# Perceiver block on one core: eight first-layer units of expert 0 and the router's products move into the last part of the self-attention pipeline

### What does this kernel compute?

```python
def ffn(x, w1, b1, w2, b2, wr, br):          # x: 1024 x 256, w1: 4 x 256 x 1024, w2: 4 x 1024 x 256
    logits = x @ wr + br                      # 1024 x 4
    topk_vals, topk_idx = top_k(logits, 2)
    gates = softmax(topk_vals)
    h = gelu(einsum('nd,edh->enh', x, w1) + b1[:, None, :], approximate=False)
    y = einsum('enh,ehd->end', h, w2) + b2[:, None, :]
    c = einsum('eh,ehd->ed', gelu(b1), w2) + b2
    return einsum('nk,nkd->nd', gates, y[topk] - c[topk] + c.sum(axis=0))

x = x + cross_attention(ctx_1024, layernorm(x), mask)
x = x + self_attention(layernorm(x))          # per batch of 64 rows, 16 heads of 16, causal
x = x + ffn(layernorm(x))
```

### What does the change do?

Eight units of expert 0 (`f`, the rows 0 to 511) are computed in `block_2`, at eight fixed places of the steps 6 to 9, as soon as `xn2T` of tiles 0 to 3 is there. TensorE writes them to bank 1, which the y parts no longer use, and ScalarE adds the bias and keeps them in a new buffer `hid0` of 8 x 512 float32. Their Gelu is applied in `block_3`, from that buffer. The router's products become a part `e` of the pipeline for each tile: six matmuls with `xn2T` as weights and four columns of `wr` moving, straight into the logits' layout, so the transposes of `block_3` fall away. In `block_3` TensorE starts with unit 8 of expert 0; ScalarE does the gates' Exp first, then all Gelus of expert 0 in the order `GELUS`, then all its high parts. The places of the gates' transposes and sums on TensorE go from after units 6 and 7 to after units 12 and 13. The banks are allocated once for both blocks. The small weights are loaded at n == 5 and not at n == 9.

```diff
-HRING = 7
+HRING = 16
+LOGITS_AT = 288
-GATE_AT = (6, 7)
+GATE_AT = (12, 13)
+GELUS = (0, 8, 1, 2, 9, 3, 4, 10, 5, 6, 11, 7, 12, 13, 14, 15)
...
-                              ("y3", -2), ("c3", 1)):
+                              ("y3", -2), ("e", 3), ("c3", 1)):
                 if 0 <= s - lag < RT:
                     run(name, s - lag)
+                if (s, name) in HIDDEN_AT:
+                    run("f", HIDDEN_AT.index((s, name)))
+
+    HIDDEN_AT = ((6, "d2"), (7, "b2"), (7, "d2"), (8, "b2"), (8, "d2"), (9, "d3"), (9, "d1"), (9, "d2"))
...
+            if name == "f":          # ScalarE
+                act.wait_ge(W["h_full"], t + 1)
+                act.wait_ge(W["b_in"], 48)
+                act.activation(W["hid0"][:, t, :], bank[1][:, :], ACT.Identity, bias=E["b1"][:, 0, t:t + 1]).then_inc(W["h_raw"], 1)
...
+            if name == "e":          # TensorE
+                pe.wait_ge(S["xn2T_low"], t + 1)
+                pe.wait_ge(S["wr_low"], 1)
+                for k in range(KD):
+                    mm = split_pair(pe, bank[5][:, LOGITS_AT + E4 * t:LOGITS_AT + E4 * t + E4],
+                                    lambda q: xn2T[:, k, q, t * P:(t + 1) * P], lambda q: E["wr"][:, k, q, :],
+                                    k == 0, k == KD - 1)
+                mm.then_inc(W["logit_full"], 1)
+            if name == "f":
+                pe.wait_ge(W["w1_in"], 32)
+                pe.wait_ge(S["xn2T_low"], RT // 2)
+                if t == 0:
+                    pe.wait_ge(S["y_low"], 4 * RT)
+                else:
+                    pe.wait_ge(W["h_raw"], t)
+                for k in range(KD):
+                    mm = split_pair(pe, bank[1][:, :], lambda q: E["w1"][:, k, q, t * P:(t + 1) * P],
+                                    lambda q: xn2T[:, k, q, 0:512], k == 0, k == KD - 1)
+                mm.then_inc(W["h_full"], 1)
...
+            if e.off == 0:           # block_3, ScalarE
+                for m in GELUS:
+                    if m == 14:
+                        act.wait_ge(gateT_full, 1)
+                        act.activation(gate_rows[:, :], gate_bank[0:E4 * RT, 0:P], ACT.Copy).then_inc(gateT_out, 1)
                     gelu(m)
...
+                for m in range(2 * HT):
+                    high(m)
...
-        pe.wait_ge(wr_done, 1)       # block_3, TensorE
-        for side in range(2):
-            for k in range(KD):
-                mm = split_pair(pe, rT_bank[side][0:E4, :], lambda q: wr[:, k, q, :],
-                                lambda q: xn2T[:, k, q, HALF[side]], k == 0, k == KD - 1)
-            mm.then_inc(rT_full, 1)
-        for t in range(RT):
-            pe.wait_ge(rT_out, 1 + t // 4)
-            mm = pe.transpose(logit_bank[:, t * E4:(t + 1) * E4], rT[:, t * P:(t + 1) * P], ident[0:E4, 0:E4])
-        mm.then_inc(r_full, 1)
...
         def hidden(e, m):
             half, t = divmod(m, HT)
-            wait(pe, h_gelu, e, 16, m - 1)
+            if m >= 2 and (e.off > 0 or m >= HT + 2):
+                wait(pe, h_gelu, e, 16, gelus(e, m - 2))
...
-            for m in range(2 * HT):
+            for m in range(HT if e.off == 0 else 0, 2 * HT):
                 hidden(e, m)
```

More of the change, by code:

```diff
@@ L1028, in constants @@
     late_y = sb("late_y", [P, 4096], F32R)
+    with ExitStack() as same:
+        hid0 = same.enter_context(nc.sbuf_tensor("hid0", [P, HT, 512], F32))
+    wv = sb("wv", [P, KD, 2, INNER], F32R)
     return {"keyT": late[:, :].rearrange("p (k q n) -> p k q n", k=KD, q=2),
@@ L1038, in constants @@
             "o_home": late_y[:, :].rearrange("p (b k q n) -> p b k q n", b=2, k=KD, q=2),
-            "wv": sb("wv", [P, KD, 2, INNER], F32R),
+            "wv": wv, "hid0": hid0,
             "stage": sb("stage", [P, CH + 1, D], F32),
@@ L1053, in constants @@
             "b_in": ctx.enter_context(nc.semaphore("b_in")),
+            "h_full": ctx.enter_context(nc.semaphore("h_full")),
+            "h_raw": ctx.enter_context(nc.semaphore("h_raw")),
+            "logit_full": ctx.enter_context(nc.semaphore("logit_full")),
             "ident": ctx.enter_context(nc.sbuf_tensor("ident", [P, P], F32)),
@@ L1067, in shared, with block_2 @@
     }
-def block_2(nc, ins, o_scratch, w_scratch, x2, xn2T, E, W, ctx):
+def block_2(nc, ins, o_scratch, w_scratch, bank, x2, xn2T, E, W, ctx):
     def sb(name, shape, dt):
@@ L1107, in block_2 @@
     rstd = sb("rstd2", [P, 2, 2], F32)
-    bank = [ctx.enter_context(nc.psum_tensor(f"bank2_{n}", [P, 512], F32)) for n in range(8)]
     wout, wqk, xin = W["wout"], W["wqk"], W["stage"]
@@ L1173, in _ @@
             load_o(sp, units[n % ORING], o_scratch, n, o_in[n % ORING])
-            if n == 9:
+            if n == 5:
                 sp.dma_start(E["wrraw"][:, :, :], ins["wr"].rearrange("(k p) n -> p k n", p=P)).then_inc(W["r_in"], 16)
@@ L1229, in run @@
                                ).then_inc(S["attT_high"], 1)
+            if name == "f":
+                act.wait_ge(W["h_full"], t + 1)
+                act.wait_ge(W["b_in"], 48)
+                act.activation(W["hid0"][:, t, :], bank[1][:, :], ACT.Identity, bias=E["b1"][:, 0, t:t + 1]).then_inc(W["h_raw"], 1)
+            if (name, t) == ("d3", 0):
+                act.wait_ge(W["r_in"], 16)
+                act.activation(E["wr"][:, :, 0, :], E["wrraw"][:, :, :], ACT.Copy).then_inc(S["wr_high"], 1)
             if name == "d3":
@@ L1358, in run @@
                                   ).then_inc(S["xn2_done"], 1)
+            if (name, t) == ("d3", 0):
+                dve.wait_ge(S["wr_high"], 1)
+                dve.tensor_tensor(E["wr"][:, :, 1, :], E["wrraw"][:, :, :], E["wr"][:, :, 0, :].bitcast(F32), ALU.subtract
+                                  ).then_inc(S["wr_low"], 1)
             if name == "d3":
@@ L1490, in sem @@
         return ctx.enter_context(nc.semaphore(name))
-    w1, w2, b1, b2, br, wrraw = (E[name] for name in ("w1", "w2", "b1", "b2", "br", "wrraw"))
+    w1, w2, b1, b2, br = (E[name] for name in ("w1", "w2", "b1", "b2", "br"))
     gb = sb("gb", [P, E4, HT], F32)
-    hid = W["stage"][:, :, :].rearrange("p c d -> p (c d)").rearrange("p (r n) -> p r n", r=HRING)
+    own = sb("hid", [P, 1, 512], F32)
+    kept = W["stage"][:, :, :].rearrange("p c d -> p (c d)").rearrange("p (r n) -> p r n", r=7)
+    hid = [t[:, r, :] for t, n in ((W["hid0"], HT), (kept, 7), (own, 1)) for r in range(n)]
     hT = W["hT"] + [sb(f"hT{t}", [P, 2, ROWS], F32R) for t in range(HT - 5)]
@@ L1511, in block_3 @@
     gsum = sb("gsum", [P, RT, 1], F32)
[L1512 to L1520, removed]
+    hbank, ybank, rbank = bank[0:2], [bank[2:4], bank[4:6]], bank[6:8]
+    logit_bank, gate_bank = bank[5][:, LOGITS_AT:LOGITS_AT + RT * E4], bank[4]
+    b_in, w1_in, w2_in = W["b_in"], W["w1_in"], W["w2_in"]
     logit_done = sem("logit_done")
@@ L1530, in block_3 @@
     gb_done = sem("gb_done")
-    h_full = sem("h_full")
+    h_full = W["h_full"]
     h_gelu = sem("h_gelu")
@@ L1544, in block_3, with gelus @@
     HALF = [slice(half * 512, half * 512 + 512) for half in range(2)]
+    def gelus(e, m):
+        return (GELUS.index(m) if e.off == 0 else m) + 1
     block = ctx.enter_context(nc.Block())
@@ L1569, in _ @@
     def _(act):
[L1570 to L1574, removed]
+        act.wait_ge(g_max, 1)
+        act.activation(gate[:, :, :], gate[:, :, :], ACT.Exp).then_inc(g_exp, 1)
         act.wait_ge(b_in, 48)
@@ L1578, in _ @@
         for e in experts:
-            lag = HRING - 1 if e.off == 0 else 3
             def gelu(m):
[L1582 to L1585, removed]
+                t = m % HT
+                if e.off == 0 and m < HT:
+                    act.wait_ge(W["h_raw"], m + 1)
+                    act.activation(hid[m], hid[m], ACT.Gelu).then_inc(h_gelu, 1)
+                else:
+                    wait(act, h_full, e, 16, m + 1)
+                    wait(act, h_done, e, 16, m + 1 - HRING)
+                    act.activation(hid[m % HRING], hbank[m % 2][:, :], ACT.Gelu, bias=b1[:, e.off, t:t + 1]).then_inc(h_gelu, 1)
             def high(m):
@@ L1589, in high @@
                 wait(act, h_gated, e, 16, m + 1)
-                act.activation(hT[t][:, 0, HALF[half]], hid[:, m % HRING, :], ACT.Copy).then_inc(h_high, 1)
-            for m in range(2 * HT + lag):
-                if m < 2 * HT:
-                    gelu(m)
[L1595 to L1602, removed]
+                act.activation(hT[t][:, 0, HALF[half]], hid[m % HRING], ACT.Copy).then_inc(h_high, 1)
+            if e.off == 0:
[3 more added lines that the diff above has]
+                        act.activation(gate_rows[:, :], gate_bank[0:E4 * RT, 0:P], ACT.Copy).then_inc(gateT_out, 1)
+                    gelu(m)
+                for m in range(2 * HT):
+                    high(m)
+            else:
+                for m in range(2 * HT + 3):
+                    if m < 2 * HT:
+                        gelu(m)
+                    if m >= 3:
+                        high(m - 3)
```

(14 more changed lines are left out.)

8 lines of the change are left out of this document (3 added, 5 removed).

### What did one profiled run look like?

One profiled execution on the slowest core, in us unless ns is written; L12 is line 12 of the kernel. 1 busy time (PEld: TensorE's weight loads), 2 busy tenths in 40 slices (PEclk: granted clock), 3 DMA queues, 4 the chain that ended last, 5 costly groups with the idle time before them and its releaser, 6 DMA issues. The chain is left out here.

```text
span 1928.7 us, 31948 instructions
## 1 busy us (share of the span) xinstructions
PE 1810.5 (94%) x10231; PEld 1574.5 (82%) x10231; DVE 1339.4 (69%) x3147; ACT 951.6 (49%) x1661; POOL 603.6 (31%) x647
## 2 busy tenths in 40 slices
PE   5889999999999999999999999999999788768998
PEld 4678888888888888888888888888888677746886
DVE  6577767677776777676777777676866346746666
ACT  4545555454545454555546454545454323324444
POOL 3424334251515152433425151514330024420000
PEclk9999999999999999999999999999999999969999
DMA  7822313131322233131313132223311685302231
GB/s 274 290 60 79 114 36 114 46 102 46 102 69 82 79 91 90 70 113 35 113 46 102 46 102 78 73 79 99 90 48 50 242 347 229 132 1 77 88 112 41
DMA packets 125421, 197.24 MB, mean 102 GB/s; under 512 B 71568, under 2 KB 95024, under 8 KB 119216
## 3 DMA queue, kind: packets, MB, share of 16 engines
q1 hardware_dynamic: 125360, 196.45, 30.6%
HBM read 123.01 MB, written 73.42 MB: 102 GB/s over the span
## 5 line engine op out<-in xcount | busy, mean ns | idle before, releaser
L247 PE MATMUL o_bank<-probT,val 128*128 128x512 f32 x2496 | 685.1, 410 | 7.2 <-DVE probT L885 5.0
L247 PE MATMUL s_bank<-late,qkT 128*128 128x416 f32 x3072 | 626.7, 354 | 12.3 <-DVE qkT L890 10.4
L247 PEld LDWEIGHTS s_bank<-late,qkT 128*128 128x128 f32 x3072 | 570.5, 188 | 43.0 <-issue 11.5
L247 PEld LDWEIGHTS o_bank<-probT,val 128*128 128x128 f32 x2496 | 438.7, 189 | 90.0 <-DVE probT L885 11.6
L849 ACT ACTIVATE prob<-prob,negmax 128x1665 f32<-128x1665 f32 x128 | 216.2, 1689 | 379.4 <-DVE negmax L914 379.4
L885 DVE TENSOR_TENSOR probT<-t_bank,probT 128x512 fp32r<-128x512 f32 x416 | 283.2, 687 | 145.0 <-ACT probT L827 140.2
L827 ACT ACTIVATE probT<-t_bank 128x512 fp32r<-128x512 f32 x416 | 242.4, 590 | 223.2 <-PE t_bank L966 222.9
L909 DVE CUSTOM_DVE_ANT_0 prob<-s_bank,bias 128x416 f32<-128x416 f32 x512 | 296.0, 585 | 68.5 <-PE s_bank L247 67.1
L966 PE MATMUL t_bank<-ident,prob 128*128 128x128 f32 x1664 | 250.4, 273 | 11.4 <-DVE probT L885 7.3
L966 PEld LDWEIGHTS t_bank<-ident,prob 128*128 128x128 f32 x1664 | 205.5, 141 | 52.4 <-DVE probT L885 14.6
L803 POOL TENSOR_TENSOR late_y<-w_raw,late_y 128x1280 fp32r<-128x1280 f32 x16 | 48.2, 3011 | 397.8 <-ACT late_y L821 397.8
(11 more groups left out here) (203 smaller groups left out, 1924.0 us busy)
## 6 DMA issues: line engine op xcount, KB each, us to landing
o_scratch<-outT SPq DMA_DIRECT2D x32, 1024.0 KB, 4.8
stage<-in_ctx SPq DMA_DIRECT2D x48, 512.0 KB, 3.9
w_scratch<-late_y SPq DMA_DIRECT2D x16, 1280.0 KB, 6.4
ffn_w<-o_scratch SPq DMA_DIRECT2D x10, 2048.0 KB, 7.9
qk<-qk_scratch SPq DMA_DIRECT2D x16, 1024.0 KB, 6.8
ffn_w<-w_scratch SPq DMA_DIRECT2D x16, 1024.0 KB, 6.3
late_y<-o_scratch SPq DMA_DIRECT2D x6, 2048.0 KB, 10.0
w_raw<-in_wall SPq DMA_DIRECT2D x16, 640.0 KB, 7.0
```

The source lines that it names most:

```text
L247: mm = pe.matmul(out, weights(a), moving(b), start=first and n == 0, stop=last and n == 2)
```

### How long did it take before?

| what | value |
|---|---|
| median of 3 runs | 1931.0 us (1929.92 to 1932.41) |
| the profiled execution's own time | 1930.56 us, span 1928.7 us |
| TensorE busy | 1810.5 us (94%) |
| VectorE / ScalarE / GpSimd busy | 1339.4 / 951.6 / 603.6 us |
| step s = 6 of `block_2`, from its b2 on TensorE to that of s = 7 | 1677.11 to 1690.06 us |
| step s = 7, the same | 1690.06 to 1704.00 us |
| last low part of `xn2T`, VectorE | 1726.53 to 1726.96 us |
| first unit of expert 0 begins on TensorE | 1733.60 us |
| first `project` of expert 0 begins on TensorE | 1764.95 us |
| table loads of ScalarE about the gates' Exp (L1597, L1585) | 1.28 us each |
| high part (L1590), low part (L1663) of a unit | 0.62 us, 0.69 us |

### What was expected?

No single engine was taken to bind: dependences bound the last self-attention steps. From 1931 us, 15 us gained in the expert block and 5 us paid in the pipeline gave 1921 us, range 1914 to 1929 us.

### Did it help?

The kernel now needs 0.73% less time.

| what | before | after |
|---|---|---|
| median (lowest to highest) | 1931.7 us (1929.92 to 1932.6, 4 runs) | 1917.17 us (1914.93 to 1919.34, 4 runs) |
| ratio, 95% interval | | 0.9927 [0.9915, 0.9939] |
| span of the profiled execution | 1928.7 us | 1917.5 us |
| TensorE busy | 1810.5 us (94%) | 1814.2 us (95%) |
| table loads of ScalarE about the gates' Exp | two, 1.28 us each | one, 1.28 us |

The kernel became 14.5 us faster by the medians. The four executions after fall in two pairs: 1919.3 us at a mean granted clock of 0.985 and 0.986, and 1915.0 us at 0.989 twice. The profiled one is of the slower pair.

A forecast was written before the change was run, and what follows sets the result against it.

The forecast's parts named there:

- The 15 us of the expert block: From the self-attention's end, expert 0's second layer ends after 48 us instead of 63, with router and eight units gone: 15 us gained.
- Its new waits: Expert block: waits for Gelus among what stays, and VectorE feeding the second layer at about 1.4 us a unit.
- The loss at the start of the second layer: Expert block: high parts come behind all Gelus and VectorE feeds the second layer, leaving some 4 us of new idle time.
- The 5 us paid in the pipeline: Pipeline cost of units and parts `e`: 3 us with the clock high, 18 us low; clock expected up mostly, so 5 us.
- The router's parts `e`: Pipeline: eight parts of an estimated 0.7 us each, the first four meeting steps without spare room.
- The clock's gain: Pipeline: more work on TensorE should hold the clock up for most of the stretch, though not all.
- The strongest case against: Steps 7 to 9: clock stays low, each unit takes 2.92 us, the pipeline ends 18 us later; 1934 us.

### Why was the prediction right, and where it was not?

The forecast was 1921 us: 15 us gained in the expert block, behind the self-attention pipeline, and 5 us paid in the last steps of that pipeline. The kernel took 1917.17 us beside 1931.7. The main cause of the gain is the stretch between the end of the self-attention and expert 1, which fell from 60.3 to 45.0 us: work left it, and the hidden units that stayed got enough buffers not to wait for each other. From its step 6 on the pipeline took up the work at no cost, because the added matmuls kept TensorE's clock up.

**The 15 us of the expert block were right in sum.** The forecast laid it out as 63 us falling to 48; both ends were some 3 us too long and the difference held (15.3). Its new waits were named and came: TensorE waits 1.26 us for the first Gelu; ScalarE's high parts stand behind all Gelus, so the second layer started after 2.11 us of idle TensorE, and then VectorE fed it at 1.26 us a unit (forecast: 1.4). The loss at the start of the second layer was put at some 4 us and came to 6.1: the 2.11, and 9.53 us for 24 matmuls that took 5.58 before.

**What the 15 us consist of was not seen.** The forecast gave all of it to the router and the eight units. The change also deepens the ring of hidden buffers from seven to sixteen, and with this alone in the kernel before, the block fell by 6.1 us and the kernel from 1932.65 to 1926.58 us. In the old kernel a Gelu had to wait for the low part seven units back, and a unit came every 2.03 us instead of every 1.40. The router moved on top of that took off 2.7 us, and the eight units with the new order 6.5: together 15.3. The split of the last two depends on which comes first: with the units and the new order but the router still in the block, they take off 5.1 us and the router 4.1. How much of that is the units and how much the order, which also spares one table load of 1.28 us, was not separated. Either way the eight units, 11.2 us of TensorE at their back-to-back pace of 1.40 us, bring little more than half of that at most, since ScalarE's and VectorE's passes over all sixteen units stayed in the block. That these held it up is shown: with only the order of ScalarE's passes and of the gates' matmuls changed, the block fell by another 6.4 us, to 39.0, and TensorE had no wait left from its first unit on.

**The 5 us paid in the pipeline were mis-sized.** This is the step of the sum that failed: it had 3 us at full clock and 18 us at the low one, and took 5. With the eight units computed in the pipeline and thrown away, and nothing else changed, the pipeline from step 6 on took 46.7 us against 49.4: it paid 2.7 us back. In the changed kernel it took 48.0 us in the first profile, whose stretch from step 8 on had a clock of 0.85, and 46.6 and 46.7 in two others, with 0.92 there. Two things were priced too high.
- The router's parts `e`, one for each tile of 128 rows, were put at 0.7 us each, the first four of them in full steps without spare room. Only three fall in such steps (3 to 5). They are 0.72 us long there and lie in a wait of 0.74 us in front of the 24 matmuls that end the step: with the router moved and no units, steps 4 and 5 took 19.91 and 19.94 us, as without, and the pipeline behind them 0.4 us more.
- The clock's gain was only set against the units' cost. The old kernel ran steps 6, 7 and the rest at granted clocks of 0.90, 0.72 and 0.59; with the units these are 1.00, 1.00 and 0.92, and a six-matmul product of step 7 took 1.67 us where it had taken 2.92. With only three units added, those of steps 6 and 7, the first two stretches were at 1.00 and took 12.2 and 13.2 us, and the rest fell back to 0.53. So the units hold the clock where they are. The Trainium skill, "TensorE: Matmul & The Clock Gate", section "What's actually happening", says that the throttled state is the default and activity releases it; these windows agree. The loss told next, which came while TensorE worked on, does not follow from it.

**The strongest case against, 1934 us at the low clock, did not come,** because its premise does not hold in most of this place: the units themselves are what ends the low clock there. Single units of steps 8 and 9 still took 2.76 and 2.91 us.

**A loss that no term had.** In the profiled execution 4.3 us of the 15.3 were lost again before any unit ran: one step of the full pipeline took 24.2 us instead of 19.9, with TensorE at 1.2 GHz for some ten microseconds while it worked on. Two of the four executions were 4.2 us longer than the other two, with clocks to match. Without such a step the same kernel's profile has a span of 1910.3 to 1910.7 us, 18 us under the old one: 15.3 in the block and 2.8 in the pipeline. The forecast of 1921 us came within 4 us of the median partly because this loss stood in for the pipeline's cost that did not exist; that much of its closeness is luck.

**What stays open.** Whether the router's parts in the full steps bring on this fall of the clock, and what else does. Three of seven profiles with them show it and none of seven without; but among executions of the same program some have it and some have not. With the three parts moved out of these steps the kernel took 1915.68 us, at mean clocks of 0.987 to 0.990, and with a better order of the block on top 1912.06 us at 0.987 and 0.988; neither matches what either explanation had forecast in full.

### What carries over to other kernels?

Work that is ready early and is put into the waits of a dependence-bound pipeline can have a negative price: it keeps TensorE's clock up for the work around it, so measure it by computing it twice and throwing one away. Before the gain of a moved block is booked, take every buffer count that the change touches and test it alone: here nine more buffers were 6 of the 15 us. When TensorE's work in a stretch has been cut (here from 54.0 to 40.1 us), look at the order of the passes on ScalarE and VectorE next; here one more reordering took 6.4 us off the stretch, as much as the eight units with their first order (6.5), though the medians (1912.12 and 1912.85 us) did not show it.

### What did the runs show of the hardware that was not expected?

- The granted clock fell to 1.2 GHz while TensorE worked on: in steps 3 to 5 TensorE is busy 16.7 to 17.3 of 19.9 us, with no wait above 1.2 us, and in three profiles one of steps 4 and 5 has a stretch of about ten microseconds in which y3 takes 2.5 to 2.8 us for 1.66 and a1 5.2 to 5.5 for 3.11. The cost is 4.2 us; in three other profiles step 5 loses 1.0 us, at a mean of 0.92.
- More matmuls, less time: eight products of 1.6 us added to the pipeline shortened it from 49.4 to 46.7 us.
- Six matmuls with four moving columns take 0.72 us, 0.12 us each, against 0.23 us each with 512 columns back to back (11.16 us for 48). Their six loads of 128x128 weights take 0.75 us in the same stretch (1677.30 to 1678.05), as long as the matmuls: with so few columns the weight loads set the pace.
- ScalarE's switch from Exp to Gelu cost 1.28 us and no more here: Exp ends at 1733.53, the load runs from 1733.54 to 1734.82, and the next activation starts at 1734.84 us.
